# Two matrix products of a graph layer, with operands split into f16 pairs in place of 32-bit pairs

### What does this kernel compute?

```python
def gat_layer(x, W, a_s, a_d, b, edge_index, concat):      # the L0 layer: two of these, 8 heads, then 1
    h = (x @ W).reshape(n, H, C)
    alpha_s = jnp.einsum('nhc,hc->nh', h, a_s)
    alpha_d = jnp.einsum('nhc,hc->nh', h, a_d)
    e = jax.nn.leaky_relu(alpha_s[src] + alpha_d[dst], NEG_SLOPE)
    m = jax.ops.segment_max(e, dst, num_segments=n)
    e = jnp.exp(e - m[dst])
    denom = jax.ops.segment_sum(e, dst, num_segments=n)
    alpha = e / (denom[dst] + EPS)
    out = jax.ops.segment_sum(h[src] * alpha[:, :, None], dst, num_segments=n)
    return out.reshape(n, H * C) + b
...
h = jnp.maximum(_layernorm(x), 0.0)
h = jax.nn.elu(gat_layer(h, W1, a_src1, a_dst1, b1, edge_index, concat=True))
x = x + gat_layer(h, W2, a_src2, a_dst2, b2, edge_index, concat=True)
h = jnp.maximum(_layernorm(x), 0.0)
x = x + _L1_gnn_ref(h, edge_index, W, b)                   # a graph convolution with W, 768 x 768
```

### Which lines change?

z, W1, h and W2 become f16 pairs. W1, W2 and h are multiplied by a power of two before the split, and the products by the inverse when they leave PSUM. The powers come from sums of squares of the whole of W1, b1 and W2: ScalarE takes them during the counting, in 16 instructions over three tiles of W1 each, one over b1 and 24 over two rows of tiles of W2 each, which are loaded for this alone (24 loads of 768 KB, through four places). A load of W1 or W2 waits until the place's squares are summed. A matmul adds the sums over the partitions, and VectorE turns the totals into powers in a chain of six steps ahead of the first unit's exponents. The first two tiles of W1 are split after these exponents and not before them. The pads keep all other tiles at their addresses.

```diff
-        zh = sb("z_high", [P, KT, HALF], F32R)
-        zl = sb("z_low", [P, KT, HALF], F32R)
+        zh = sb("z_high", [P, KT, HALF], F16)
+        sb("pad_z_high", [P, 2 * KT * HALF], U8)
+        zl = sb("z_low", [P, KT, HALF], F16)
...  (w1h, w1l, w2h, w2l, hh, hl in the same way)
+        def stage_w2(sp, n):
+            if W2_LAST[n] is not None:
+                sp.wait_ge(s_fsq, 2 * H + 1 + W2_LAST[n] + 1)
+            r = W2_PLACE[n]
+            sp.dma_start(w2_stage(r), W2v[:, 2 * n:2 * n + 2, :]).then_inc(s_w2sq[r] if r < 2 else s_w[r], 16)
...  (SyncE)
                     if h >= 1:
                         sp.wait_ge(s_v, 2 * KT * (h - 1) + 2 * (k + 1))
+                        sp.wait_ge(s_fsq, 2 * (h - 1) + k // 3 + 1)
                     sp.dma_start(wv[:, k, :], W1n[:, k, h, :]).then_inc(s_w[k], 16)
...
+            for n in range(6):
+                stage_w2(sp, n)
             sp.wait_ge(s_v, 2 * KT * H)
+            for n in range(6, 8):
+                stage_w2(sp, n)
...
             sp.dma_start(as_row[:], logit_rows[0:1, :].to_broadcast([P, N])).then_inc(m_as, 16)
+            for n in range(8, 4 * KT):
+                stage_w2(sp, n)
+            sp.wait_ge(s_fsq, 2 * H + 1 + 4 * KT)
...  (VectorE)
-            dve.tensor_tensor(hl[:, i % 3, :], et[:, i % 2, :], f32(hh[:, i % 3, :]), ALU.subtract).then_inc(m_hl, 1)
+            dve.scalar_tensor_tensor(out=hl[:, i % 3, :], in0=et[:, i % 2, :], scalar=H_SCALE, in1=hh[:, i % 3, :],
+                                     op0=ALU.mult, op1=ALU.subtract).then_inc(m_hl, 1)
...
+        def power_scales(dve):
+            dve.wait_ge(s_total, 1)
+            dve.tensor_reduce(norms, ps[:, 4, 0:8 * KT].rearrange("p (w n) -> p w n", w=2), mybir.AxisListType.X,
+                              ALU.add).then_inc(s_scale, 1)
...  (five more steps, each behind the one before)
             maxima_ab(dve, 0, 0)
-            for i in range(2):
-                w1_low(dve, at, 0, i)
+            power_scales(dve)
...  (ScalarE)
+        def squares_w1(act, n):
+            h, part = divmod(n, 2)
+            for k in range(3 * part, 3 * part + 3):
+                act.wait_ge(s_w[k], 16 * (h + 1))
+            if n >= 1:
+                act.wait_ge(s_fsq, n)
+            act.activation(square_junk[:, 0:3 * D], wv[:, 3 * part:3 * part + 3, :].rearrange("p k d -> p (k d)"),
+                           ACT.Square, accum_out=square_sums[:, 0, n:n + 1]).then_inc(s_fsq, 1)
+        def squares_w2(act, n):
...  (waits for the load of pair n)
+            act.activation(square_junk[:, 0:2 * D], w2_stage(W2_PLACE[n]).rearrange("p c d -> p (c d)"), ACT.Square,
+                           accum_out=square_sums[:, 1, n:n + 1]).then_inc(s_fsq, 1)
...
             for b in range(NT):
                 high_digit(act, 1, b)
+            squares_w1(act, 11)
             keep_turned_x(act, range(0, 6))
-            scalar_hots(act, 2)
+            scalar_hots(act, 2, {3: 12, 8: 13, 14: 14, 20: 15})
+            squares_b1(act)
+            for n in range(4):
+                squares_w2(act, n)
             for b in range(NT):
                 high_digit(act, 2, b)
...
+            for n in range(4, 4 * KT):
+                squares_w2(act, n)
             for b in range(NT):
                 high_digit(act, 3, b)
...
-            act.activation(hh[:, i % 3, :], et[:, i % 2, :], ACT.Copy).then_inc(m_hh, 1)
+            act.activation(hh[:, i % 3, :], et[:, i % 2, :], ACT.Identity, scale=H_SCALE).then_inc(m_hh, 1)
...  (TensorE, after the fourth set of turned tiles that follows the counting)
+                    pe.wait_ge(s_fsq, 2 * H + 1 + 4 * KT)
+                    pe.matmul(ps[:, 4, 0:8 * KT], ones_raw, square_sums.rearrange("p w n -> p (w n)"), start=True,
+                              stop=True).then_inc(s_total, 1)
```

More of the change, by code:

```diff
@@ L74, in network @@
         ct = sb("ct", [P, NT, N], U16)
+        scale = sb("scales", [P, 8], F32)
         heads = ExitStack()
@@ L127, in network @@
         mask = sb("mask_half", [P, DT, N], BF16)
-        zh = sb("z_high", [P, KT, HALF], F32R)
-        zl = sb("z_low", [P, KT, HALF], F32R)
+        zh = sb("z_high", [P, KT, HALF], F16)
+        sb("pad_z_high", [P, 2 * KT * HALF], U8)
+        zl = sb("z_low", [P, KT, HALF], F16)
+        sb("pad_z_low", [P, 2 * KT * HALF], U8)
         w1r = sb("w1_raw", [P, 2, KT, P], F32)
-        w1h = sb("w1_high", [P, 2, KT, P], F32R)
-        w1l = sb("w1_low", [P, 2, KT, P], F32R)
+        w1h = sb("w1_high", [P, 2, KT, P], F16)
+        sb("pad_w1_high", [P, 2 * 2 * D], U8)
+        w1l = sb("w1_low", [P, 2, KT, P], F16)
+        sb("pad_w1_low", [P, 2 * 2 * D], U8)
         w2r = sb("w2_raw", [P, 2, D], F32)
[L134 to L137, removed]
+        w2h = sb("w2_high", [P, 2, D], F16)
+        sb("pad_w2_high", [P, 2 * 2 * D], U8)
+        w2l = sb("w2_low", [P, 2, D], F16)
+        sb("pad_w2_low", [P, 2 * 2 * D], U8)
+        hh = sb("h_high", [P, 3, HALF], F16)
+        sb("pad_h_high", [P, 2 * 3 * HALF], U8)
+        hl = sb("h_low", [P, 3, HALF], F16)
+        sb("pad_h_low", [P, 2 * 3 * HALF], U8)
         ab_rows = [sb(f"ab_rows{i}", [P, 2, HALF], F32) for i in range(2)]
@@ L214, in network, with w2_stage @@
         half_col = flat(tb[:])[:, 512:513]
+        square_sums = flat(tb[:])[:, 528:528 + 4 * KT * 2].rearrange("p (w n) -> p w n", w=2)
+        norms = flat(tb[:])[:, 600:602]
+        exponent_bits = [flat(tb[:]).bitcast(I32)[:, 604 + 2 * n:606 + 2 * n] for n in range(4)]
+        square_junk = flat(a2[:]).bitcast(BF16)
+        W1_SCALE, W2_SCALE, H_SCALE, H_BACK, H2_BACK = (scale[:, n:n + 1] for n in range(5))
+        def w2_stage(r):
+            if r < 2:
+                return work[:].rearrange("p b c -> p (b c)")[:, 2 * r * D:2 * (r + 1) * D].rearrange("p (c d) -> p c d", d=D)
+            return wv[:, 2 * r - 2:2 * r, :]
+        W2_PLACE = [n % 2 if n < 6 else (n - 4) % 4 for n in range(4 * KT)]
+        W2_TURN = [W2_PLACE[:n].count(r) for n, r in enumerate(W2_PLACE)]
+        W2_LAST = [max((m for m in range(n) if W2_PLACE[m] == r), default=None) for n, r in enumerate(W2_PLACE)]
         v_junk = junk[:, 0:2, 0:D]
@@ L258, in network @@
         s_mst = sem("masks_stored")
+        s_fsq = sem("weight_squares_summed")
+        s_w2sq = [sem(f"w2_pair_loaded{r}") for r in range(2)]
+        s_total = sem("square_totals_ready")
+        s_scale = sem("scale_steps")
         m_first = sem("first_rows_ready")
@@ L581, in _ @@
                 sp.sem_inc(s, 32 + S)
+            for n in range(6):
+                stage_w2(sp, n)
             sp.wait_ge(s_v, 2 * KT * H)
+            for n in range(6, 8):
+                stage_w2(sp, n)
             for i in range(2):
                 sp.dma_start(w2r[:, i, :], W2v[:, i, :]).then_inc(m_w2[i], 16)
-            sp.dma_start(a2[:, 0, :], env["a_s2"].to_broadcast([P, D])).then_inc(m_a2, 16)
-            sp.dma_start(a2[:, 1, :], env["a_d2"].to_broadcast([P, D])).then_inc(m_a2, 16)
             sp.wait_ge(s_lr, 2)
@@ L591, in _ @@
             sp.dma_start(as_row[:], logit_rows[0:1, :].to_broadcast([P, N])).then_inc(m_as, 16)
+            for n in range(8, 4 * KT):
+                stage_w2(sp, n)
+            sp.wait_ge(s_fsq, 2 * H + 1 + 4 * KT)
+            sp.dma_start(a2[:, 0, :], env["a_s2"].to_broadcast([P, D])).then_inc(m_a2, 16)
+            sp.dma_start(a2[:, 1, :], env["a_d2"].to_broadcast([P, D])).then_inc(m_a2, 16)
             sp.wait_ge(s_bank, NT * NG)
@@ L619, in _ @@
             pool.tensor_copy(ident_b[:], ident[:]).then_inc(s_const, 1)
+            pool.memset(square_sums, 0.0).then_inc(s_const, 1)
             pool.memset(ones_raw, 1.0).then_inc(s_const, 1)
@@ L872, in z_low @@
             dve.wait_ge(m_zh, at(j, KT, k + 1))
-            dve.tensor_tensor(zl[:, k, :], zt[:, k % 2, :], f32(zh[:, k, :]), ALU.subtract).then_inc(m_zl, 1)
+            dve.tensor_tensor(zl[:, k, :], zt[:, k % 2, :], zh[:, k, :], ALU.subtract).then_inc(m_zl, 1)
         def w1_low(dve, at, j, i):
             dve.wait_ge(m_w1h, at(j, KT, i + 1))
-            dve.tensor_tensor(w1l[:, i % 2, :, :], w1r[:, i % 2, :, :], f32(w1h[:, i % 2, :, :]),
-                              ALU.subtract).then_inc(m_w1l, 1)
+            dve.scalar_tensor_tensor(out=w1l[:, i % 2, :, :], in0=w1r[:, i % 2, :, :], scalar=W1_SCALE,
+                                     in1=w1h[:, i % 2, :, :], op0=ALU.mult, op1=ALU.subtract).then_inc(m_w1l, 1)
         def w2_low(dve, at, j, i):
             dve.wait_ge(m_w2h, at(j, KT, i + 1))
-            dve.tensor_tensor(w2l[:, i % 2, :], w2r[:, i % 2, :], f32(w2h[:, i % 2, :]),
-                              ALU.subtract).then_inc(m_w2l, 1)
+            dve.scalar_tensor_tensor(out=w2l[:, i % 2, :], in0=w2r[:, i % 2, :], scalar=W2_SCALE,
+                                     in1=w2h[:, i % 2, :], op0=ALU.mult, op1=ALU.subtract).then_inc(m_w2l, 1)
         def h_negative(dve, at, j, i):
@@ L897, in h_low @@
```

(92 more changed lines are left out.)

### What did one profiled run look like?

One profiled execution on the slowest core, in us unless ns is written; L12 is line 12 of the kernel. 1 busy time (PEld: TensorE's weight loads), 2 busy tenths in 40 slices (PEclk: granted clock), 3 DMA queues, 4 the chain that ended last, 5 costly groups with the idle time before them and its releaser, 6 DMA issues.

```text
span 1807.7 us, 24920 instructions
## 1 busy us (share of the span) xinstructions
PE 1766.7 (98%) x8764; PEld 1185.5 (66%) x8764; DVE 1379.8 (76%) x2448; ACT 779.5 (43%) x1206; POOL 2.3 (0%) x11
## 2 busy tenths in 40 slices
PE   7999999899999999999999999999999999999999
PEld 3444445757576676858585776758576766789659
DVE  8989768858778787787878787787778777678821
ACT  3677135725244344435353444444353443458220
POOL 0000000000000000000000000000000000000000
PEclk9999999999999999999999999999999999999999
DMA  7453120322241413222233414232241314301001
GB/s 265 132 147 90 48 71 35 111 75 79 82 127 35 136 37 116 65 89 82 71 91 114 134 25 127 56 96 74 77 110 59 99 35 138 131 13 39 9 28 70
DMA packets 129087, 154.32 MB, mean 85 GB/s; under 512 B 21528, under 2 KB 97864, under 8 KB 126672
## 3 DMA queue, kind: packets, MB, share of 16 engines
q1 hardware_dynamic: 126848, 146.55, 27.0%
q10 hardware_dynamic: 2128, 6.29, 0.9%
HBM read 145.91 MB, written 6.91 MB: 85 GB/s over the span
## 4 chain that ended last, share of the span: by engine, by line
PE 75%; DVE 10%; DMA 6%; ACT 4%; issue 4%; SPq 0%; DVEq 0%; ACTq 0%
PE ps L1833 24%; PE ps L1866 15%; PE ps L1853 14%; PE ps L1727 11%; DMA ab_dram<-ab 4%; PE ps L2006 3%; PE ps L2014 3%; PE ps L1778 2%; DMA w_raw<-in_L_gnn_W_dram 2%; DVE w_low L882 1%; ACT h_high L1470 1%; DVE tb L833 1%; DVE w_low L877 1%; DVE h_low L898 1%; DVE work L893 1%
## 5 line engine op out<-in xcount | busy, mean ns | idle before, releaser
L1833 PE MATMUL ps<-p_high,xh 128*128 128x512 f16 x720 | 273.6, 380 | 2.2 <-DVE work L869 2.2
L1833 PE MATMUL ps<-p_low,xh 128*128 128x512 f16 x720 | 273.2, 380 | 0.0
L1833 PE MATMUL ps<-p_high,xl 128*128 128x512 f16 x720 | 273.1, 379 | 0.0
L1727 PE MATMUL ps<-dst_hot,src_hot 128*128 128x512 f16 x1024 | 224.7, 382 | 11.9 <-DVE dst_hot L709 6.1
L1853 PE MATMUL ps<-z_high,w_high 128*128 128x512 f32 x576 | 225.7, 392 | 5.9 <-DVE w_low L877 4.8
L1853 PE MATMUL ps<-z_high,w_low 128*128 128x512 f32 x576 | 224.2, 389 | 0.0
L1853 PE MATMUL ps<-z_low,w_high 128*128 128x512 f32 x576 | 224.2, 389 | 0.0
L1727 PEld LDWEIGHTS ps<-dst_hot,src_hot 128*128 128x128 f16 x1024 | 100.6, 98 | 135.5 <-DVE src_hot L707 7.0
L1441 ACT ACTIVATE z_high<-work 128x512 fp32r<-128x512 f32 x96 | 60.6, 631 | 236.6 <-DVE work L869 236.6
L1866 PE MATMUL ps<-w_high,h_high 128*128 128x512 f32 x760 | 150.8, 340 | 1.1 <-DVE w_low L882 1.1
L1866 PE MATMUL ps<-w_high,h_low 128*128 128x512 f32 x760 | 147.8, 337 | 0.0
(11 more groups left out here) (246 smaller groups left out, 2827.2 us busy)
## 6 DMA issues: line engine op xcount, KB each, us to landing
w_raw<-in_L_gnn_W_dram SPq DMA_DIRECT2D x192, 384.0 KB, 3.7
wv<-in_L_gnn_W_dram SPq DMA_DIRECT2D x48, 384.0 KB, 3.7
mask_half<-mask_dram SPq DMA_DIRECT2D x14, 1024.0 KB, 8.1
as_row<-logit_rows SPq DMA_DIRECT2D x16, 512.0 KB, 6.1
ab_rows<-ab_dram SPq DMA_DIRECT2D x15, 512.0 KB, 4.9
arow<-in_L_gnn_a_src_dram SPq DMA_DIRECT2D x8, 384.0 KB, 4.8
arow<-in_L_gnn_a_dst_dram SPq DMA_DIRECT2D x8, 384.0 KB, 5.9
xt<-in_x_dram ACTq DMA_DIRECT2D x1, 3072.0 KB, 22.8
```

Source lines behind the costliest of these rows:

```text
L1727: mm = pe.matmul(ps[:, b, :], src_hot[:, c % RING, b * P:(b + 1) * P], dst_hot[:, c % RING, :], start=(j == 0), stop=(j == CG - 1))
L1833: mm = pe.matmul(bank[(k + 1) % 2], a[:, s, kk], b[j][:, s, :], start=(s == 0 and n == 0), stop=(s == NT - 1 and n == 2))
```

### How fast was the old version?

| what | value |
|---|---|
| time, median of 3 runs | 1812.47 us (1809.88 to 1813.0) |
| profiled execution: its time, its span | 1809.84 us, 1807.7 us |
| TensorE busy, share of the span | 1766.7 us, 98% |
| VectorE busy | 1379.8 us, 76% |
| ScalarE busy | 779.5 us, 43% |
| chain that ended last | PE 75%, DVE 10%, DMA 6%, ACT 4%, issue 4% |
| granted TensorE clock, mean | 0.996 |
| moved by DMA in the first six of 40 slices | 265, 132, 147, 90, 48, 71 GB/s |
| load of one 384 KB tile of W1 in the counting, issue to landing | 3.7 us |

### What was expected?

The prediction took TensorE to bound the units: 46 us less for cheaper products, 3 us taken off for waits, and 20 us of added delay in the counting gave 1812.5 - 43 + 20 = 1789 us, range 1770 to 1805.

### What happened to the run time?

Slower: a run takes 0.67% more time than it did.

The changed kernel takes 1820.83 us (median of 5 runs, 1817.34 to 1825.95) where the kernel before takes 1809.88 us (5 runs): a ratio of 1.0067, 95% interval 1.0049 to 1.0084. It is slower. The prediction was 1789 us, faster, and its range ended at 1805.

What follows compares the result with a forecast made beforehand.

Steps and rivals of the forecast that it cites:

- the price of the products: TensorE in the units: 0.19 us less per h tile, 0.29 per h W2 tile, 96 of each, 46 us less.
- that the units would follow TensorE: Units: TensorE, busy 98% without gaps, sets the time; VectorE, busy some 78%, keeps up.
- waits that now show: Units: 3 us taken off the 46 us gain for waits no longer hidden.
- 20 us of delay: Counting: some 80 us more ScalarE squaring, mostly in its idle time, with 20 us added to the total.
- the turned x: Counting: squares before the turned x is kept and among the one-hots delay it by 4 to 5 us.
- four pairs of W2: Counting: four pairs squared before the third group's high digits, two loaded only after the first two are summed, about 7 us.
- the chain of powers: Counting: the chain turning the totals into powers adds 1 to 2 us.
- The 16 loads in the last group: Counting: 768 KB loads through four places take 48 us at 265 GB/s against ScalarE's 42.69 us wait; some 6 show.
- The strongest way to the other side: Counting: W2 loads at 140 GB/s take 90 us, 47 beyond the wait; with 15 us other delay, about 1829 us.

### Why was the prediction wrong?

**The main cause.** The products got 2.9 us cheaper in each unit, and the unit did not get shorter, because another path of nearly the same length lay beside TensorE's: SyncE stores 1024 four-byte numbers, waits 9 to 11 us until they have landed, loads them back as rows, and only then issues the next loads of W1; ScalarE and VectorE then have to split that tile and work off the rest of the unit. The 14 units took 1152.9 us after the change and 1151.4 before, with 32 us less of TensorE. With that wait, and the load of the rows that follows it, moved behind the next loads of weights and nothing else changed, the changed kernel took 1783.8 us. That was in a later set of runs on one chip, in which the kernel before takes 1806.2 us and the changed kernel would take about 1818 (an estimate by the ratio 1.0067); its units took 79.8 us instead of 82.35. In the kernel before the same edit made no difference that can be told (1803.5 us; ratio 0.9991, interval 0.9981 to 1.0001): there TensorE's path was about as long as the one through the store.

**Right: the price of the products.** Forecast were 0.19 us less for a tile of h and 0.29 for a tile of h W2. A tile of each together went from 8.26 to 7.78 us, which is the forecast 0.48. TensorE's busy time fell from 1766.7 to 1730.8 us, 36 us and not the 46 forecast. A part of the rest is the clock: cut into 14 equal slices, the stretch of the units has three with a mean granted clock of 0.96 to 0.98 after the change and one of 0.98 before, which is some 5 us of TensorE's time (an estimate: 0.06 of an 82 us slice). What makes up the other 5 stays open.

**Wrong: that the units would follow TensorE.** The prediction said that tile follows tile without a gap, that VectorE is busy for some 78% and keeps up, and took off 3 us for waits that now show. All of the gain went into waits: in the 14 units TensorE stands idle for 43 us (1152.9 less 1109.9 busy) where it was 9 (1151.4 less 1142.4), and it waits for VectorE's low parts and sums. A gapless TensorE says which path is the longest, not by how much. VectorE's busy share says nothing of a path that goes from DMA to ScalarE and VectorE and back, and holds SyncE's waits. The wait for the store was in the trace of before too: in one unit from the issue of the store at 743.21 to the issue of the rows at 752.17, and in the profile's chain of work that ended last with 4% of the span. The prediction gave it no term.

**Wrong: that the scaled splits cost nothing in the units.** They had no term in the sum. Each scaled instruction is about 90 ns longer on ScalarE and 60 on VectorE (the low part of W1 went from 952 to 1012 ns, that of h from 692 to 751), and they lie on the very path that now sets the unit: with the scales left out of the units and all else as in the changed kernel it took 1798.7 us (against about 1818 in that set of runs), its units 81.1 us. So of the 2.9 us that the products gave, the path without the scales lets through some 1.1 us (82.24 less 81.1; the two traces are of different sets of runs), and the scales took that back. That the two add up to almost nothing is a coincidence of this kernel.

**Mis-sized: the counting.** Forecast were 20 us of delay, measured 12.1 at the second unit's denominator product; with the sums left out and the powers as constants the kernel took 1803.3 us (against about 1818 in that set of runs) and reached that point at 361.9 us, as before the change. What cost was ScalarE's order of work, as forecast: the squares ahead of the turned x, and four pairs of W2 ahead of the third group's digits, which started at 188.4 us and not at 177.7. By steps, the turned x came 5.3 us late where 4 to 5 were forecast, the four pairs cost 5.4 more where 7 were forecast, and about 1.2 came between the last digits and the first exponential, where the chain of powers with its forecast 1 to 2 lies. The 16 loads in the last group, forecast to show with 6 us, did not show: their squares ended before the digits were due. The strongest way to the other side that was named, these loads running at 140 GB/s with about 1829 us in all (1831 by the terms it gives), is not what happened: they ran at 396 GB/s. That the measured 1820.8 us lies near it is luck; the kernel is slower because the gain in the units was missing.

### What carries over to other kernels?

Before work is taken off the engine that bounds a loop, follow the second-longest path round that loop, with the waits of the queue that issues its loads, and price the change on it too; the most that can be won is the distance between the two, and here it was smaller than the gain. A path that stands in the chain of the profile with a few per cent, as the store did with 4%, is such a neighbour. A queue that waits for a slow store in front of loads that others need is worth reordering first: issue the store, issue the loads, then wait. A factor that is read per partition is not free where the instruction lies on such a path: here it cost some 90 ns for each instruction on ScalarE and 60 on VectorE.

### What did the runs show of the hardware?

- A matmul of 512 columns starts 0.216 us after the one before in f16 and 0.227 in the 32-bit form, weights loaded anew each time; over the mix of 512 and 256 columns a matmul costs 0.163 us (3.90 / 24) against 0.174 (4.18 / 24). The loads of weights took 98 ns against 188 and were hidden in both.
- A store of 1024 four-byte numbers took 8.9 to 11.4 us over the stores of the changed kernel, 10.4 in the median; a load of 384 KB takes 3.7 us from issue to landing (also the median).
- A 384 KB load issued 3.6 us behind such a store in the same queue, without a wait for the store, landed 10.71 us after its issue. The Trainium skill's page "DMA: Bandwidth & Descriptors", section "Queues, rings and completion order", says that each DMA engine consumes a queue's descriptors in the order of its ring; this late landing agrees with it. That the load would land sooner from another queue was not tried.
- The 16 loads of 768 KB in the counting's last group ran faster than the first slice of before had suggested (265 GB/s): their squares start at 217.47 us for the first and 247.26 for the last, 1.99 us each, so 396 GB/s.
